# Start of an AdaLN block: first batch's input transposed into four banks, its modulation on two engines, key weight's high parts on ScalarE

## The chip, the cores and the metric

The kernel runs on one core of a Trainium2 chip. The metric is the device time of one execution in microseconds (us); the time before is the median of three runs. The engines are named as in the profile: PE is TensorE (PEld its weight loads), DVE VectorE, ACT ScalarE, POOL GpSimd and SP SyncE, which here only issues DMAs.

## What is computed

The reference is an AdaLN transformer block in float32: four batches of 512 rows and 512 columns, linear attention with 16 heads, and a gated feed-forward part with a Walsh-Hadamard transform. Cut to what matters:

```python
mod = (silu(c) @ wmod).reshape(4, 6, 1, 512)
sa, ca, ga, sb, cb, gb = (mod[:, i] for i in range(6))
ga, gb = (sign(g) * maximum(abs(g), 0.25) for g in (ga, gb))
h = layernorm(x) * (1 + ca) + sa
# attention: q, k, v = h @ w.T + b per head, qp = elu(q)+1, kp = elu(k)+1
kv = einsum('bhsd,bhse->bhde', kp, v)
z = einsum('bhsd,bhd->bhs', qp, kp.sum(axis=2))
attn = einsum('bhsd,bhde->bhse', qp, kv) / (z + 1e-6)
x = x + ga * (attn @ o_w.T + o_b)
h = layernorm(x) * (1 + cb) + sb
hidden = fwht(silu(h @ W1.T) * (h @ W3.T))
x = x + gb * (hidden @ W2.T)
```

## The kernel before

Every large matmul works on operands split into a high and a low float32r part: `x_hi` is a copy of `x` rounded to float32r, `x_lo` is `x - x_hi`, and three matmuls (hi times hi, hi times lo, lo times hi; `three`, lines 545 to 547) replace one. So each operand costs two more passes of other engines: a copy (mostly ScalarE) and a subtraction (GpSimd or VectorE). In the profile's names, `w_hi`, `w_lo` are the weights' parts, `h_hi`, `h_lo` those of the modulated, transposed layer norm.

A batch has four row tiles of 128 (`TT`) and four column tiles of 128 (`KT`), the contraction steps kt 0 to 3. Stages run per batch b: key, value and query projections (`project_tile`), the key-value product, normaliser, attention and output projection of the batch before; the feed-forward part follows for all batches. The order on each engine is written out by hand, engine by engine, with semaphores between them; nothing is scheduled. Each engine executes its instructions in the order of the program.

The change concerns the start. SyncE issues, in this order, `c`, the first two sections of `wmod` with x of batch 0 between them, the key weight into `raw0` (line 451), `kb_bc`, the value weight in 16 pieces (line 389), two biases, `wmx`; then it waits until all key transposes are done (`k_tr`) and issues the query weight into `raw0` in 16 pieces. Meanwhile the shift and scale of the modulation are made: TensorE multiplies `cT` with `wm` (line 676), ScalarE copies the rows out (`mr`, line 940), TensorE turns them into columns with 16 matmuls of 4 columns (line 682) and VectorE writes them to `modc` (lines 1228, 1230). VectorE normalises batch 0 in place in `xa` (line 1086).

Then x of batch 0 is transposed on TensorE (four transposes of 128 by 128 per kt, line 585) into the two banks `tr` in turn, kt 2 and 3 after ScalarE's modulation has read kt 0 and 1. ScalarE modulates (`modulate`: bank to `val`, line 853, then `val` to `h_hi`, line 843), GpSimd subtracts (`h_lo`, `to_lo`, line 1477). The key weight, whose banks are `k_bank`, is transposed by TensorE too (`key_weight`, line 694); VectorE casts each kt to `w_hi` (line 1110) and subtracts to `w_lo` (line 1112), both from the bank. The first key tile needs, for each kt, `w_ready` and `split_lo` (in `project_tile`). Behind the key weight VectorE adds the key bias (line 1135), makes kp (line 1149), transposes the value weight (line 1104) and subtracts for it (line 1116).

Of the kernel before, what the change touches and what calls it, by code (L numbers as in the profile page):

```python
# [26 lines left out]
P = 128  # L27
# [20 lines left out]
def build(nc, x, q_w, q_b, k_w, k_b, v_w, v_b, o_w, o_b, W1, W2, W3, c, wmod, out):  # L48
# [5 lines left out]
    with ctx:  # L54
# [149 lines left out]
        k_bank = [bank[6], bank[7], bank[4], bank[5]]  # L204
# [19 lines left out]
        g_ps, col_ps, sel_ready, cT_zero = sem("g_ps"), sem("col_ps"), sem("sel_ready"), sem("cT_zero")  # L224
        k_tr, ld_k = sem("k_tr"), [sem(f"ld_k{k}") for k in range(KT)]
# [51 lines left out]
        for kt in range(KT):  # L277
            use(tr_at, ("h", 0, kt))
            use_split(("h", 0, kt), act_at)
# [69 lines left out]
        def att_banks(g):  # L349

            return (kv_bank[0], kv_bank[1]) if g % 2 else (zb, ab)

# [31 lines left out]
        def _(sp):  # L384
# [75 lines left out]
            sp.wait_ge(tr_full, tr_at[("h", 0, KT - 1)] + 1)  # L460
# [81 lines left out]
        def _(pe):  # L542
# [45 lines left out]
            def project_tile(kind, b, t):  # L588
# [6 lines left out]
                for kt in range(KT):  # L595
                    if t == 0 and b == 0:
                        pe.wait_ge(w_ready, KT * w + kt + 1)
                    if t == 0 and kind in ("k", "o"):
                        pe.wait_ge(split_lo, split_at[("h" if kind == "k" else "a", b, kt)] + 1)
# [88 lines left out]
            def key_weight(kt):  # L688

                pe.wait_ge(ld_k[kt], 16)  # L690
                if kt == 3:
                    pe.wait_ge(mod_ready, 2)
                for o in range(KT):
                    mm = nc.tensor.transpose(k_bank[kt][:, o * P:(o + 1) * P], raw0[:, o, kt * P:(kt + 1) * P], ident[:, :])
                mm.then_inc(k_tr, 1)
# [10 lines left out]
            transposes("h", 0, xa, range(2))  # L706
# [5 lines left out]
            transposes("h", 0, xa, range(2, 3))  # L712
            key_weight(0)
            transposes("h", 0, xa, range(3, 4))
            for kt in range(1, KT):
                key_weight(kt)
# [119 lines left out]
        def _(act):  # L836
# [109 lines left out]
            modulate("h", 0)  # L946
# [112 lines left out]
        def _(dve):  # L1059
# [46 lines left out]
            def key_weight(kt):  # L1106

                ps = k_bank[kt][:, :]
                dve.wait_ge(k_tr, kt + 1)
                nc.vector.tensor_copy(w_hi[KW][:, kt, :], ps).then_inc(w_hi_done, 1)  # L1110
                dve.wait_ge(w_hi_done, kt + 1)
                nc.vector.tensor_tensor(w_lo[KW][:, kt, :], ps, w_hi[KW][:, kt, :].bitcast(F32), ALU.subtract).then_inc(w_ready, 1)
# [158 lines left out]
            modulation(1, bank[5][:, KT * NB:], 1.0)  # L1271
            for kt in range(KT):
# [154 lines left out]
        def _(pool):  # L1427
# [69 lines left out]
            for kt in range(KT):  # L1497
                to_lo(("h", 0, kt))
# [93 lines left out]
```

## Time and profile before

| | us |
|---|---|
| median of 3 runs | 861.44 |
| lowest and highest run | 860.98, 864.0 |
| the profiled execution | 862.31 |
| its span | 860.6 |
| PE busy in it | 812.6 |

The span is what the trace covers, from the first to the last instruction; all times of the rows count from its start. A busy PE isn't PE at its peak: the granted clock (PEclk, 1.00 is full) says at which of its two levels TensorE runs. Starts and ends of one engine's operations can overlap a little, since they are pipelined.

### The profile page before, as it was taken

Reading aid. Unit: us, or ns where it says so; the run is one execution under the profiler, and the core shown is the slowest. Engines: PE = TensorE matmul, PEld = TensorE weight load, DVE = VectorE, ACT = ScalarE, POOL = GpSimd, SP = SyncE. Lnnn points to the kernel's source line nnn. Section 1 sums busy time; section 2 is a strip of 40 time slices with the busy share of each in tenths; the row PEclk is TensorE's granted clock in tenths of the full one; section 3 lists DMA queues with packets and bytes.
Section 4 is the critical chain, followed back from the end, with each engine's and each line's share of the span. In section 5 each row is a group of like instructions: output and inputs, shape, how many; then the busy total and the mean of one; then the engine's idle time right before and its main releaser. Section 6 shows DMA issues by size and latency. Waiting matters only on the chain.

```text
span 860.6 us, 10704 instructions
## 1 busy us (share of the span) xinstructions
PE 812.6 (94%) x3609; PEld 649.4 (75%) x3609; DVE 421.9 (49%) x651; ACT 282.9 (33%) x453; POOL 372.5 (43%) x289
## 2 busy tenths in 40 slices
PE   6896998998999899999999999999999999999997
PEld 3773676776778578778888888888888888888885
DVE  4877455656667746534434334334434434443333
ACT  3546545455456334422212212122112112211111
POOL 4346224734745755655325424522532542442232
PEclk8999998999999999999999999999999999999999
DMA  8854411621454245111101101100200200000112
GB/s 238 179 134 151 119 50 49 195 62 50 139 123 142 97 155 129 23 39 24 26 25 23 27 26 19 30 24 10 39 11 18 44 0 24 0 0 1 49 53 94
DMA packets 134907, 56.86 MB, mean 66 GB/s; under 512 B 113484, under 2 KB 115536, under 8 KB 134872
## 3 DMA queue, kind: packets, MB, share of 16 engines
q1 hardware_dynamic: 134872, 56.42, 25.2%
q8 instruction: 19, 0.31, 0.1%
q14 instruction: 16, 0.13, 0.1%
HBM read 43.79 MB, written 12.60 MB: 66 GB/s over the span
## 4 chain that ended last, share of the span: by engine, by line
PE 81%; DVE 7%; ACT 4%; issue 3%; POOL 2%; DMA 2%; SPq 1%; POOLq 0%; DVEq 0%; ACTq 0%
PE bank L545 25%; PE bank L546 25%; PE bank L547 25%; PE bank L585 1%; PE bank L648 1%; DVE c_tr L1122 1%; DVE c_lo L1127 1%; DMA w_hadamard_scratch<-c_tr 1%; PE bank L676 1%; PE bank L661 1%; DMA wm<-in_L_wmod_dram 1%; ACT val L853 1%; DVE val L1149 1%; POOL h_lo L1477 1%; POOL f_lo L1461 1%
## 5 line engine op out<-in xcount | busy, mean ns | idle before, releaser
L378 POOL TENSOR_TENSOR x1res<-x1res,ot 128x512 f32<-128x512 f32 x126 | 163.1, 1295 | 204.4 <-DVE ot L1388 193.9
L545 PE MATMUL bank<-h_hi,f_hi 128*128 128x512 f32 x512 | 202.0, 395 | 2.1 <-POOL h_lo L1477 1.4
L547 PE MATMUL bank<-h_hi,f_lo 128*128 128x512 f32 x512 | 201.4, 393 | 0.0
L546 PE MATMUL bank<-h_lo,f_hi 128*128 128x512 f32 x512 | 201.4, 393 | 0.0
L1388 DVE TENSOR_TENSOR ot<-bank,gb_bc 128x512 f32<-128x512 f32 x128 | 87.9, 691 | 97.2 <-POOL x1res L378 59.9
L1402 DVE TENSOR_TENSOR hid<-bank,gate 128x512 f32<-128x512 f32 x64 | 44.2, 691 | 169.5 <-PE bank L547 166.0
L1030 ACT ACTIVATE gate<-bank 128x512 f32<-128x512 f32 x64 | 38.2, 597 | 235.8 <-PE bank L547 235.8
L545 PEld LDWEIGHTS bank<-h_hi,f_hi 128*128 128x128 f32 x512 | 96.5, 188 | 24.9 <-POOL h_lo L1477 2.2
L547 PEld LDWEIGHTS bank<-h_hi,f_lo 128*128 128x128 f32 x512 | 96.5, 189 | 21.8
L546 PEld LDWEIGHTS bank<-h_lo,f_hi 128*128 128x128 f32 x512 | 96.6, 189 | 21.6
L1035 ACT ACTIVATE hd_hi<-hid 128x512 fp32r<-128x512 f32 x64 | 40.5, 632 | 188.4 <-DVE hid L1402 188.4
L545 PE MATMUL bank<-f_hi,hd_hi 128*128 128x512 f32 x256 | 100.1, 391 | 1.1 <-DVE hd_lo L1404 1.1
L547 PE MATMUL bank<-f_hi,hd_lo 128*128 128x512 f32 x256 | 99.8, 390 | 0.0
L546 PE MATMUL bank<-f_lo,hd_hi 128*128 128x512 f32 x256 | 99.7, 389 | 0.0
L1461 POOL TENSOR_TENSOR f_lo<-ftr,f_hi 128x1024 fp32r<-128x1024 f32 x15 | 36.4, 2429 | 107.0 <-ACT f_hi L920 107.0
L1404 DVE TENSOR_TENSOR hd_lo<-hid,hd_hi 128x512 fp32r<-128x512 f32 x64 | 46.3, 724 | 44.7 <-ACT hd_hi L1035 44.7
L1477 POOL TENSOR_TENSOR h_lo<-val,h_hi 128x512 fp32r<-128x512 f32 x32 | 40.9, 1289 | 39.1 <-ACT h_hi L843 38.6
L545 PEld LDWEIGHTS bank<-f_hi,hd_hi 128*128 128x128 f32 x256 | 48.1, 188 | 11.7 <-DVE hd_lo L1404 1.6
L546 PEld LDWEIGHTS bank<-f_lo,hd_hi 128*128 128x128 f32 x256 | 48.1, 188 | 10.1
L547 PEld LDWEIGHTS bank<-f_hi,hd_lo 128*128 128x128 f32 x256 | 48.1, 188 | 10.1
L545 PE MATMUL bank<-w_hi,h_hi 128*128 128x512 f32 x128 | 51.8, 405 | 2.4 <-DVE w_lo L1116 2.2
L546 PE MATMUL bank<-w_lo,h_hi 128*128 128x512 f32 x128 | 50.6, 395 | 0.0
(166 smaller groups left out, 1191.5 us busy)
## 6 DMA issues: line engine op xcount, KB each, us to landing
fraw<-in_L_ffn_W_dram SPq DMA_DIRECT2D x256, 32.0 KB, 1.9
wmx<-in_L_wmod_dram SPq DMA_DIRECT2D x4, 1024.0 KB, 5.1
c_raw<-in_L_ffn_W_dram SPq DMA_DIRECT2D x32, 128.0 KB, 2.9
xt<-_attn_hidden_states_dram SPq DMA_DIRECT2D x16, 256.0 KB, 2.9
w_hadamard_scratch<-c_tr SPq DMA_DIRECT2D x8, 512.0 KB, 4.2
x_scratch<-xt SPq DMA_DIRECT2D x16, 256.0 KB, 2.4
f2raw<-w_hadamard_scratch SPq DMA_DIRECT2D x8, 512.0 KB, 3.6
x1res<-x_scratch SPq DMA_DIRECT2D x4, 1024.0 KB, 7.4
```

Source lines behind the costliest of these rows:

```text
L378: eng.tensor_tensor(xr, xr, ot[:, t % 2, :], ALU.add).then_inc(added, 1)
L545: nc.tensor.matmul(o, l_hi, r_hi, start=first, stop=False)
L546: nc.tensor.matmul(o, l_hi, r_lo, start=False, stop=False)
L547: return nc.tensor.matmul(o, l_lo, r_hi, start=False, stop=last)
L585: mm = nc.tensor.transpose(tr[tr_at[key] % 2][:, t * P:(t + 1) * P], src[:, t, kt * P:(kt + 1) * P], ident[:, :])
L1030: nc.scalar.activation(gate32[:, :], gate_ps[:, :], ACT.Silu).then_inc(gate_used, 1)
L1035: nc.scalar.activation(hd_hi[:, i, :], hid32[:, :], ACT.Copy).then_inc(hid_hi, 1)
L1388: nc.vector.tensor_tensor(ot[:, t % 2, :], out_ps[t][:, :], gb_bc[:, b, :], ALU.mult).then_inc(contrib, 1)
L1402: nc.vector.tensor_tensor(hid32[:, :], up_ps[:, :], gate32[:, :], ALU.mult).then_inc(up_used, 1)
L1404: nc.vector.tensor_tensor(hd_lo[:, i, :], hid32[:, :], hd_hi[:, i, :].bitcast(F32), ALU.subtract).then_inc(hid_lo, 1)
L1461: nc.gpsimd.tensor_tensor((f1_lo, f3_lo)[which][par][:, :, :], ftr[:, :, :], (f1_hi, f3_hi)[which][par][:, :, :].bitcast(F32), ALU.subtrac ...
L1477: nc.gpsimd.tensor_tensor(lo, val_tile(key), hi.bitcast(F32), ALU.subtract).then_inc(split_lo, 1)
```

## The change

For batch 0 alone, the four transposed column tiles get a bank each (`h0_bank`: banks 2, 3, 4, 6), and `k_bank` becomes banks 7, 5, 2, 3, the last two again once kt 0 and kt 1 have been modulated. ScalarE modulates kt 0 and 2 into `lin`, VectorE kt 1 and 3 into `neg`; each casts its own to `h_hi`. The subtraction to `h_lo` is GpSimd's for kt 0, 2 and 3 and VectorE's for kt 1. The key weight's high parts are copied by ScalarE, the low parts stay with VectorE. The diff, without the new semaphores' declarations and the loop that no longer counts batch 0's tiles among the uses of `tr` and `val`:

```diff
-        k_bank = [bank[6], bank[7], bank[4], bank[5]]
+        h0_bank = [bank[2], bank[3], bank[4], bank[6]]
+        k_bank = [bank[7], bank[5], bank[2], bank[3]]
...
+        h0_tile = [lin[:, 0, :], neg[:, 0, :], lin[:, 1, :], neg[:, 1, :]]
...
-            sp.wait_ge(tr_full, tr_at[("h", 0, KT - 1)] + 1)
+            sp.wait_ge(h0_tr, KT)
             load_xa(1)
...
-                    if t == 0 and kind in ("k", "o"):
+                    if t == 0 and b == 0 and kind == "k":
+                        if kt == 1:
+                            pe.wait_ge(h0_lo_dve, 1)
+                        else:
+                            pe.wait_ge(h0_lo, max(kt, 1))
+                    elif t == 0 and kind in ("k", "o"):
...
             def key_weight(kt):
                 pe.wait_ge(ld_k[kt], 16)
-                if kt == 3:
+                if kt == 1:
                     pe.wait_ge(mod_ready, 2)
+                elif kt == 2:
+                    pe.wait_ge(h0_val, 1)
+                elif kt == 3:
+                    pe.wait_ge(h0_val_dve, 1)
...
-            transposes("h", 0, xa, range(2))
+            def first_transposes(kts):
+                pe.wait_ge(xhat_ready, TT)
+                for kt in kts:
+                    for t in range(TT):
+                        mm = nc.tensor.transpose(h0_bank[kt][:, t * P:(t + 1) * P], xa[:, t, kt * P:(kt + 1) * P], ident[:, :])
+                    mm.then_inc(h0_tr, 1)
+
+            first_transposes(range(2))
...
-            transposes("h", 0, xa, range(2, 3))
-            key_weight(0)
-            transposes("h", 0, xa, range(3, 4))
-            for kt in range(1, KT):
+            first_transposes(range(2, KT))
+            for kt in range(KT):
                 key_weight(kt)
...
             act.wait_ge(mod_ready, 2)
-            modulate("h", 0)
+            for n, kt in enumerate((0, 2)):
+                act.wait_ge(h0_tr, kt + 1)
+                nc.scalar.activation(h0_tile[kt], h0_bank[kt][:, :], ACT.Identity,
+                                     bias=modc[:, 0, kt, 0:1], scale=modc[:, 1, kt, 0:1]).then_inc(h0_val, 1)
+                act.wait_ge(h0_val, n + 1)
+                nc.scalar.activation(h_hi[:, kt, :], h0_tile[kt], ACT.Copy).then_inc(h0_hi, 1)
+            for kt in range(KT):
+                act.wait_ge(k_tr, kt + 1)
+                nc.scalar.activation(w_hi[KW][:, kt, :], k_bank[kt][:, :], ACT.Copy).then_inc(w_hi_done, 1)
...
             def key_weight(kt):
-                ps = k_bank[kt][:, :]
-                dve.wait_ge(k_tr, kt + 1)
-                nc.vector.tensor_copy(w_hi[KW][:, kt, :], ps).then_inc(w_hi_done, 1)
                 dve.wait_ge(w_hi_done, kt + 1)
-                nc.vector.tensor_tensor(w_lo[KW][:, kt, :], ps, w_hi[KW][:, kt, :].bitcast(F32), ALU.subtract).then_inc(w_ready, 1)
+                nc.vector.tensor_tensor(w_lo[KW][:, kt, :], k_bank[kt][:, :], w_hi[KW][:, kt, :].bitcast(F32), ALU.subtract).then_inc(w_ready, 1)
...
             modulation(1, bank[5][:, KT * NB:], 1.0)
+            dve.wait_ge(mod_ready, 2)
+            for n, kt in enumerate((1, 3)):
+                dve.wait_ge(h0_tr, kt + 1)
+                nc.vector.tensor_scalar(h0_tile[kt], h0_bank[kt][:, :], modc[:, 1, kt, 0:1], modc[:, 0, kt, 0:1],
+                                        ALU.mult, ALU.add).then_inc(h0_val_dve, 1)
+                dve.wait_ge(h0_val_dve, n + 1)
+                nc.vector.tensor_copy(h_hi[:, kt, :], h0_tile[kt]).then_inc(h0_hi_dve, 1)
+                if kt == 1:
+                    dve.wait_ge(h0_hi_dve, 1)
+                    nc.vector.tensor_tensor(h_lo[:, kt, :], h0_tile[kt], h_hi[:, kt, :].bitcast(F32), ALU.subtract).then_inc(h0_lo_dve, 1)
...
             rstd_of(0)
-            for kt in range(KT):
-                to_lo(("h", 0, kt))
+            for n, kt in enumerate((0, 2, 3)):
+                if kt == 3:
+                    pool.wait_ge(h0_hi_dve, 2)
+                else:
+                    pool.wait_ge(h0_hi, n + 1)
+                nc.gpsimd.tensor_tensor(h_lo[:, kt, :], h0_tile[kt], h_hi[:, kt, :].bitcast(F32), ALU.subtract).then_inc(h0_lo, 1)
```

TensorE's order between the column matmuls and the first key projection, before (a row is a line of the program, an operation with its tiles and what it waits for; `raw_86` is the key weight, `xa` the input):

```order
L585 MATMUL bank<-ident,xa 128x128 [waits val_act,xhat_ready]
L585 MATMUL bank<-ident,xa 128x128 x3
L694 MATMUL bank<-ident,raw_86 128x128 [waits ld_k0]
L694 MATMUL bank<-ident,raw_86 128x128 x3
L585 MATMUL bank<-ident,xa 128x128 [waits val_act,xhat_ready]
L585 MATMUL bank<-ident,xa 128x128 x3
L694 MATMUL bank<-ident,raw_86 128x128 [waits ld_k1]
L694 MATMUL bank<-ident,raw_86 128x128 x3
L694 MATMUL bank<-ident,raw_86 128x128 [waits ld_k2]
L694 MATMUL bank<-ident,raw_86 128x128 x3
L694 MATMUL bank<-ident,raw_86 128x128 [waits mod_ready,ld_k3]
L694 MATMUL bank<-ident,raw_86 128x128 x3
```

The same place after the change:

```order
L721 MATMUL bank<-ident,xa 128x128 [waits xhat_ready]
L721 MATMUL bank<-ident,xa 128x128 x7
L705 MATMUL bank<-ident,raw_86 128x128 [waits ld_k0]
L705 MATMUL bank<-ident,raw_86 128x128 x3
L705 MATMUL bank<-ident,raw_86 128x128 [waits mod_ready,ld_k1]
L705 MATMUL bank<-ident,raw_86 128x128 x3
L705 MATMUL bank<-ident,raw_86 128x128 [waits h0_val,ld_k2]
L705 MATMUL bank<-ident,raw_86 128x128 x3
L705 MATMUL bank<-ident,raw_86 128x128 [waits h0_val_dve,ld_k3]
L705 MATMUL bank<-ident,raw_86 128x128 x3
L547 MATMUL bank<-w_hi_49,h_hi 128x512 [waits h0_lo,w_ready,mod_ready]
```

The transposes of the input stand together, ahead of all those of the key weight, and no longer wait for a modulation; the key steps 2 and 3 wait for one instead.

VectorE's order from the modc copies to the first key tile, before:

```order
L1230 COPY modc<-bank 128x16 [waits wm_used]
L1228 TENSOR_SCALAR modc<-bank 128x16
L1110 CAST w_hi_49<-bank 128x512 [waits k_tr]
L1112 TENSOR_TENSOR w_lo_53<-bank,w_hi_49 128x512 [waits w_hi_done]
L1110 CAST w_hi_49<-bank 128x512 [waits k_tr]
L1112 TENSOR_TENSOR w_lo_53<-bank,w_hi_49 128x512 [waits w_hi_done]
L1110 CAST w_hi_49<-bank 128x512 [waits k_tr]
L1112 TENSOR_TENSOR w_lo_53<-bank,w_hi_49 128x512 [waits w_hi_done]
L1110 CAST w_hi_49<-bank 128x512 [waits k_tr]
L1112 TENSOR_TENSOR w_lo_53<-bank,w_hi_49 128x512 [waits w_hi_done]
```

And after:

```order
L1251 COPY modc<-bank 128x16 [waits wm_used]
L1249 TENSOR_SCALAR modc<-bank 128x16
L1296 TENSOR_SCALAR neg<-bank,modc 128x512 [waits h0_tr,mod_ready]
L1299 CAST h_hi<-neg 128x512 [waits h0_val_dve]
L1302 TENSOR_TENSOR h_lo<-neg,h_hi 128x512 [waits h0_hi_dve]
L1296 TENSOR_SCALAR neg<-bank,modc 128x512 [waits h0_tr]
L1299 CAST h_hi<-neg 128x512 [waits h0_val_dve]
L1133 TENSOR_TENSOR w_lo_53<-bank,w_hi_49 128x512 [waits w_hi_done] x4
```

The casts of the key weight went to ScalarE; two modulations, two casts and a subtraction came in ahead of the key weight's low parts, which are now four in a row.

ScalarE's order after the rows of `mr`, before:

```order
L853 ACTIVATE val<-bank,modc 128x512 [waits tr_full,mod_ready]
L843 ACTIVATE h_hi<-val 128x512 [waits val_act]
L853 ACTIVATE val<-bank,modc 128x512 [waits tr_full]
L843 ACTIVATE h_hi<-val 128x512 [waits val_act]
L853 ACTIVATE val<-bank,modc 128x512 [waits tr_full]
L843 ACTIVATE h_hi<-val 128x512 [waits val_act]
L853 ACTIVATE val<-bank,modc 128x512 [waits split_lo,tr_full]
L843 ACTIVATE h_hi<-val 128x512 [waits val_act]
```

And after:

```order
L964 ACTIVATE lin<-bank,modc 128x512 [waits h0_tr,mod_ready]
L967 ACTIVATE h_hi<-lin 128x512 [waits h0_val]
L964 ACTIVATE lin<-bank,modc 128x512 [waits h0_tr]
L967 ACTIVATE h_hi<-lin 128x512 [waits h0_val]
L970 ACTIVATE w_hi_49<-bank 128x512 [waits k_tr] x4
```

Two of four modulations left, and the four copies of the key weight stand behind the other two.

## Rows read from the trace of the kernel before

**Rows 1.** The page, busy time: us, share of the span, instructions.

```profile
PE 812.6 (94%) x3609; PEld 649.4 (75%) x3609; DVE 421.9 (49%) x651; ACT 282.9 (33%) x453; POOL 372.5 (43%) x289
```

**Rows 2.** Chain that ended last, 26 to 40 us: start us, us, who.

```profile
26.22 0.70 DVE w_lo L1112
...
26.96 0.50 PE bank L545
...
27.71 0.23 PE bank L547
...
39.78 0.51 PE bank L545
```

**Rows 3.** All engines in order of time: start us, us, engine, line, operation [idle before].

```profile
16.06 1.85 PE L682 MATMUL bank<-sel,mr 128*128 128x4 f32 x16
...
18.23 0.78 ACT L853 ACTIVATE val<-bank,modc 128x512 f32<-128x512 f32 x1 [2.51 <-DVE modc L1228]
...
19.16 1.09 PE L585 MATMUL bank<-ident,xa 128*128 128x128 f32 x4 [1.25 <-ACT val L853]
...
19.75 5.26 POOL L1477 TENSOR_TENSOR h_lo<-val,h_hi 128x512 fp32r<-128x512 f32 x4 [6.63 <-ACT h_hi L843]
...
20.91 0.76 ACT L853 ACTIVATE val<-bank,modc 128x512 f32<-128x512 f32 x1
...
21.75 2.77 PE L694 MATMUL bank<-ident,raw 128*128 128x128 f32 x12
...
24.16 0.78 PE L545 MATMUL bank<-w_hi,h_hi 128*128 128x512 f32 x1
```

**Rows 4.** Windows, TensorE: stretch, its us, PE busy, PEclk, DMA share, GB/s.

```profile
18.00:18.50 0.50, 0.00 (x0) 0.59 0.59 93
...
24.50:25.00 0.50, 0.50 (x3) 0.58 0.80 164
```

**Rows 5.** Groups by form, DVE, first 120 us: xcount | busy us, mean ns.

```profile
L1086 DVE TENSOR_SCALAR xa<-xa,mv,rstd 128x512 f32<-128x512 f32 x8 | 3.8, 538 | 1.1 <-POOL rstd L1471 1.1
...
L1112 DVE TENSOR_TENSOR w_lo<-bank,w_hi 128x512 fp32r<-128x512 f32 x4 | 2.8, 692 | 0.1
```

**Rows 6.** The same for ACT, first 60 us.

```profile
L940 ACT ACTIVATE mr<-bank 128x512 f32<-128x512 f32 x2 | 1.2, 597 | 9.6 <-PE bank L676 9.6
```

**Rows 7.** Order of time, DVE, 31 to 54 us.

```profile
30.74 0.69 DVE L1135 TENSOR_TENSOR lin<-bank,kb_bc 128x512 f32<-128x512 f32 x1 [1.38 <-PE bank L547]
...
32.63 0.65 DVE L1116 TENSOR_TENSOR w_lo<-wtr,w_hi 128x512 fp32r<-128x512 f32 x1
...
35.36 1.17 DVE L1116 TENSOR_TENSOR w_lo<-wtr,w_hi 128x512 fp32r<-128x512 f32 x1
...
47.14 1.30 DVE L1104 STREAM_TRANSPOSE wtr<-raw 128x512 f32<-128x512 f32 x2
...
53.47 0.40 DVE L1219 TENSOR_SCALAR gs<-gs 4x512 f32<-4x512 f32 x1
```

**Rows 8.** Order of time, POOL, from 34 us.

```profile
34.25 1.73 POOL L1477 TENSOR_TENSOR kp_lo<-val,kp_hi 128x512 fp32r<-128x512 f32 x1 [9.17 <-ACT kp_hi L843]
```

**Rows 9.** Order of time, DVE, 76 to 80 us.

```profile
76.72 1.15 DVE L1219 TENSOR_SCALAR gs<-gs 4x512 f32<-4x512 f32 x1
...
79.60 1.67 DVE L1223 SCALAR_TENSOR_TENSOR gr<-gr,gs 4x512 f32<-4x512 f32 x1
```

**Rows 10.** Order of time, the SyncE queue's DMA issues, 7 to 60 us.

```profile
7.95 3.39 SPq L451 DMA_DIRECT2D raw<-in_L_attn_k_w_dram  x4
...
13.33 10.10 SPq L389 DMA_DIRECT2D raw<-in_L_attn_v_w_dram  x16
...
24.96 13.95 SPq L389 DMA_DIRECT2D raw<-in_L_attn_q_w_dram  x16
```

**Rows 11.** DMA issues, first 60 us: KB each, median us from issue to landing.

```profile
raw<-in_L_attn_k_w_dram SPq DMA_DIRECT2D x4, 256.0 KB, 6.8
...
raw<-in_L_attn_q_w_dram SPq DMA_DIRECT2D x16, 64.0 KB, 2.5
```

More of the change, by code:

```diff
@@ L224, in build @@
         g_ps, col_ps, sel_ready, cT_zero = sem("g_ps"), sem("col_ps"), sem("sel_ready"), sem("cT_zero")
+        h0_tr, h0_val, h0_hi, h0_lo = sem("h0_tr"), sem("h0_val"), sem("h0_hi"), sem("h0_lo")
+        h0_val_dve, h0_hi_dve, h0_lo_dve = sem("h0_val_dve"), sem("h0_hi_dve"), sem("h0_lo_dve")
         k_tr, ld_k = sem("k_tr"), [sem(f"ld_k{k}") for k in range(KT)]
@@ L275, in use_chunk @@
                     use(tr_at, ("chunk", n, i))
-        for kt in range(KT):
-            use(tr_at, ("h", 0, kt))
-            use_split(("h", 0, kt), act_at)
         for b in range(NB):
@@ L1496, in _ @@
             rstd_of(0)
-            for kt in range(KT):
-                to_lo(("h", 0, kt))
+            for n, kt in enumerate((0, 2, 3)):
[4 more added lines that the diff above has]
+                nc.gpsimd.tensor_tensor(h_lo[:, kt, :], h0_tile[kt], h_hi[:, kt, :].bitcast(F32), ALU.subtract).then_inc(h0_lo, 1)
             pool.wait_ge(wm_used, 3)
```

## The prediction

> **What bounds the kernel now.** I read the page's busy times first: TensorE is busy for 812.6 us of a span of 860.6 [rows 1], so only a stretch in which TensorE waits, or runs at its lower clock, can give anything. The change touches nothing behind the first key projection, so the second view is the chain that ended last, up to 40 us [rows 2]. The reader is to see who carries the end there: ahead of the projection it is VectorE, which makes high and low part of the key weight in turn until 26.92, and only then can TensorE start the fourth contraction step (kt 3) of the first key tile, at 26.96. From there TensorE runs on; the next thing that it waits for is VectorE again, at 39.78.
>
> The third view is the order of time on all engines [rows 3]. The column matmuls end at 17.91, modc is there for ScalarE at 18.23, and ScalarE modulates four times in a row. TensorE idles for 1.25 us up to 19.16, since its two transpose banks are full until the first modulation has read one. Twelve transposes then fill 19.16 to 21.75, 0.216 each, so the last twelve, begun at 21.75, end at about 24.3, and the projection, issued at 24.16, truly starts there. The fourth view is the granted clock [rows 4]: it falls to half (1.2 of 2.4 GHz) within the half microsecond from 18.0 (a mean of 0.59), and is up again at about 24.9. So 0.216 is the price of a transpose at the half level, and 0.108 the estimate for the full one.
>
> **The change, engine by engine.** The start stays as it is: up to the modc copies the instructions are the same.
>
> TensorE: 24 transposes now follow the column matmuls with no wait for their own banks. The waits on key steps 2 and 3 are for the first modulations, over at about 19.0, and these steps' turn comes after 20.9. The key weights are all issued by 11.34 and take 6.8 us to land [rows 10, 11], so they are there. From 17.95, 24 x 0.216 = 5.2 gives an end at 23.15, if the clock stays at half. If it rises halfway through the old stretch, at 21.5, some 16 are done by then and 8 x 0.108 = 0.9 gives 22.4. Before it was 24.3. Which holds is the largest open point, taken up below.
>
> ScalarE: modulation and high part for kt 0 and 2 take from 18.23 to 20.91, as the first two do now [rows 3]. Then come four copies of key weight from PSUM, 0.60 each by ScalarE's copy from PSUM into mr [rows 6]: high parts at 21.5, 22.1, 22.7 and 23.3 (with the slow transposes 23.75).
>
> VectorE: new are two modulations from PSUM, two casts and one subtraction; the four casts of key weight go. No row shows VectorE modulating. The bounds are 0.54, the same kind with two scalars but read from SBUF (xa), and 0.69, its operation with a PSUM operand (w_lo) [rows 5]; the PSUM operand decides, so 0.69. The cast from SBUF I take at xa's 0.54, between 0.40 (gs, four partitions [rows 7]) and 0.69. Dependent operations add 0.03, independent ones start about 0.08 before the end of the one ahead. So: modulation 1 from 18.24 to 18.93, its cast to 19.50, its subtraction (two SBUF operands, 0.65 alone [rows 7]) to 20.18, modulation 3 to 20.8, second cast ready to go at 20.85.
>
> GpSimd: three subtractions of 5.26/4 = 1.3 instead of four, the first able to start at 19.75, as now [rows 3]. Here the engines meet. VectorE's w_lo from SBUF takes 1.17 at 35.36 against 0.65 at 32.63; its one-operand gs takes 1.15 at 76.72 against 0.40 at 53.47; and GpSimd's subtraction at 34.25, met by a VectorE operation on SBUF, takes 1.73 [rows 7 to 9]. The later one waits for the earlier one's end, and where GpSimd has several queued VectorE comes in between (79.60: 1.67, most of a subtraction and its own time [rows 9]). With a PSUM operand VectorE isn't held up: w_lo averages 0.69 with GpSimd at work throughout [rows 3, 5]. So VectorE's subtraction, begun at 19.53, is first; GpSimd runs 20.15 to 21.4; the second cast waits till then and ends at 21.95; GpSimd goes on to 23.2 (kt 2) and 24.5 (kt 3). The four w_lo follow from 21.95, 0.61 apart: ready at 22.6, 23.25, 23.85 and 24.5.
>
> The sum, with the clock up at 21.5: step 0 starts at 22.6, with w_lo 0. A step is three matmuls of 0.23 [rows 2], 0.69. Step 1 at 23.3, step 2 at 24.0 (h_lo there at 23.2), step 3 at 24.7. Against 26.96 that is 2.26, **2.2 us** less. With the lowest prices only TensorE is left, 22.4 + 3 x 0.69 = 24.45, 2.5 less; with the cast at 0.69 and the copies at 0.63 it is about 2.0.
>
> Does it last? The V weight's chain on VectorE, which ends at 39.78, runs off the key tiles and moves with them; its weights were issued by 23.43. What doesn't move is the SyncE queue: it issues from 13.33 to 38.9 with hardly a pause, the Q weight's 16 from 24.96 on, so an earlier end of the key transposes starts nothing earlier [rows 10]. The last of the 16 lands 2.5 us after its issue [rows 11], at 41.4; VectorE first wants it at 47.14 - 2.2 = 44.9 [rows 7]. So a shift of up to 3.5 us passes.
>
> The profiled execution took 862.31, its span 860.6: 862.31 - 2.2 = 860.1. It lies 0.87 over the median of the runs, 861.44, so for the median I forecast 859.2.
>
> **Rivals.** *The clock stays at half until 24.9.* For it: in the trace before, TensorE worked without a break from 19.16 and the clock rose only 5.7 us later; as much from 17.95 would be 23.7, not 21.5. Against it: work now goes on without a break from ahead of the fall, and before, nearly all that lay between idleness and rise was transposes, which thus did not keep the clock down. At half, the transposes end at 23.15 and a step is 2 x 0.69 = 1.38: step 0 until 24.5, step 1, in which the clock rises, until 25.4, step 3 starts at 26.1. Gain 0.9, time 860.5; a rise at 23.7 gives some 860.0.
>
> The Trainium skill, page "TensorE: Matmul & The Clock Gate", section on the PE-mode transpose, says that the full clock does not engage for transposes, as they do not count as busy in the same way. By that rule the time would be this rival's. The trace is against it in part: before the rise at 24.9 stand five us of transposes and 0.7 of matmuls.
>
> *GpSimd is first where the two meet.* VectorE's subtraction is ahead by only 0.2 us (19.53 against 19.75). If its two operations ahead take 0.15 longer each, it waits until 21.0 and ends at 21.65, modulation 3 ends at 22.3, the second cast waits for GpSimd's second to 22.9 and ends at 23.4, and the w_lo end from 24.1 to 25.9. Step 3 starts at 25.9: gain 1.0, time 860.4.
>
> *The gain is swallowed later,* by a transfer that doesn't move. The slack of 3.5 us speaks against it. Time 861.4.
>
> *Slower: the projection runs at the half level.* It now begins before the clock has risen, where before the rise came within 0.7 us of the first matmul. If it stays at half through two tiles, these take 8 x 1.38 = 11.0: 23.15 + 11.0 = 34.2, where VectorE began with the second tile at 30.74 [rows 7]. The V chain hangs on that, so nearly all of the 3.4 is lost: up to 864.8. It decides from where the rise falls behind about 27: up to there the first tile ends no later than now, at 27.94 (27.71 + 0.23 [rows 2]). Against it: TensorE's work is denser than what preceded the rise at 24.9.
>
> **The numbers.** Forecast 859.2, chance 0.45; half until 24.9 or near it, 0.25; GpSimd first, 0.12; swallowed, 0.05; slower, 0.07; 0.06 for what isn't listed. The three runs before are 3 us apart, so I add about 2 on either side of the cases from 859.2 to 860.5: 857.0 to 862.4. Half a per cent, 4.3 us, is about what a measurement of this kernel can tell from no change; no case reaches it, and I leave 0.06 for faster and 0.03 for slower.
>
> **What would show it.** In the profile after: 24 transposes in one run from 17.95; the granted clock up between 21.5 and 24.9; VectorE's second cast at 1.1 us; GpSimd's first subtraction at 1.7; the last w_lo and the last h_lo both near 24.5; step 3 at 24.7; the wait for the V weight still there, ending at 37.6. I am wrong if the clock isn't up by 22, if the cast isn't held up (then TensorE alone sets 24.45), or if the V projection's start moves less than step 3 does.

## The result, and the profile after

| | before | after |
|---|---|---|
| median of 20 runs each, us | 863.64 | 860.19 |
| lowest to highest | 860.98 to 865.04 | 857.93 to 862.13 |
| profiled execution, us | 862.31 | 859.45 |
| its span | 860.6 | 857.7 |

The ratio is 0.9962 [0.9953, 0.9972]: 3.3 us less, with an interval of 2.4 to 4.1. The forecast was 859.2 with a range of 857.0 to 862.4. The time lies 1.0 above it and within the range. Of the two numbers behind it, the gain was larger than forecast (3.3 against 2.2), and the level of before was higher: the three runs shown with the kernel, median 861.44, lay low among what are now 20. The level of before came out 2.2 higher than it was taken for and the gain 1.1 larger, and these two misses partly cancel in the time.

The page of the kernel after, busy time (us, share of the span, instructions), against [rows 1]:

```profile
PE 810.6 (95%) x3609; PEld 646.1 (75%) x3609; DVE 422.5 (49%) x652; ACT 282.1 (33%) x453; POOL 371.1 (43%) x288
```

TensorE has as many matmuls and 2 us less busy time, VectorE 0.6 us more. That says only that nothing large moved. The stretch in question is read in order of time on all engines (start us, us, engine, line, operation, and the idle time before), against [rows 3]:

```profile
17.37 0.17 DVE L1249 TENSOR_SCALAR modc<-bank 128x16 f32<-128x16 f32 x1
17.57 0.78 ACT L964 ACTIVATE lin<-bank,modc 128x512 f32<-128x512 f32 x1 [2.65 <-DVE modc L1249]
17.57 0.81 DVE L1296 TENSOR_SCALAR neg<-bank,modc 128x512 f32<-128x512 f32 x1
...
18.00 1.91 PE L705 MATMUL bank<-ident,raw 128*128 128x128 f32 x16
...
18.41 0.43 DVE L1299 CAST h_hi<-neg 128x512 fp32r<-128x512 f32 x1
18.87 0.69 DVE L1302 TENSOR_TENSOR h_lo<-neg,h_hi 128x512 fp32r<-128x512 f32 x1
...
19.09 3.02 POOL L1533 TENSOR_TENSOR h_lo<-lin,h_hi 128x512 fp32r<-128x512 f32 x2 [6.63 <-ACT h_hi L967]
19.48 0.81 DVE L1296 TENSOR_SCALAR neg<-bank,modc 128x512 f32<-128x512 f32 x1
...
20.24 2.04 ACT L970 ACTIVATE w_hi<-bank 128x512 fp32r<-128x512 f32 x4
20.32 0.66 DVE L1299 CAST h_hi<-neg 128x512 fp32r<-128x512 f32 x1
20.90 2.47 DVE L1133 TENSOR_TENSOR w_lo<-bank,w_hi 128x512 fp32r<-128x512 f32 x4
...
21.68 0.47 PE L547 MATMUL bank<-w_hi,h_hi 128*128 128x512 f32 x1 [1.76 <-DVE w_lo L1133]
...
22.07 1.30 POOL L1533 TENSOR_TENSOR h_lo<-neg,h_hi 128x512 fp32r<-128x512 f32 x1
...
23.84 0.39 PE L547 MATMUL bank<-w_hi,h_hi 128*128 128x512 f32 x1
```

Start at modc, ready at 17.54 (17.37 + 0.17); all distances below are from there, since the start before it differs by some tenths from one execution to the next. ScalarE and VectorE modulate side by side. The 16 key transposes are one group from 18.00 to 19.91, 0.12 each, and TensorE then stands idle for 1.76 us until VectorE's first w_lo. Before, the last twelve began at 21.75. VectorE is the bound of the first step: its modulation takes 0.81, its first cast 0.43, its second 0.66, and from 20.32 it works without a pause to 23.37, where the fourth w_lo ends, 5.83 behind modc. From step 0 on TensorE carries the chain itself: steps 0 to 3 follow one another without a wait, 2.16 us from 21.68 to 23.84, and the last w_lo and h_lo are there 0.47 before step 3 starts. GpSimd's last subtraction ends at 23.37 too, and ScalarE's last copy at 22.28. The first matmul of step 3 starts at 23.84, 6.30 behind modc; before it was 26.96, 8.76 behind 18.20 [rows 2, 3]. That is 2.46 us.

The same chain as at the end of [rows 2], the wait for the V weight, in order of time on VectorE and TensorE from 35 us:

```profile
35.79 1.46 DVE L1137 TENSOR_TENSOR w_lo<-wtr,w_hi 128x512 fp32r<-128x512 f32 x2
...
36.49 0.54 PE L547 MATMUL bank<-w_hi,h_hi 128*128 128x512 f32 x1 [2.23 <-DVE w_lo L1137]
```

What is called the V projection's start here and in the tables, as ahead of the result, is the matmul behind this wait. Counted from the first key matmul it is the 55th in both kernels: 48 belong to the four key tiles, and the six between them and the wait are the first two contraction steps of the first V tile. So the wait is for the V weight's third part. It ends 18.95 behind modc, before 21.58 [rows 2]. So 2.63 us arrive there, nothing of the gain is lost on the way, and the wait of 2.23 us for VectorE is the same as in the trace before.

Windows on TensorE (stretch, its us, PE busy, count, PEclk, DMA share, GB/s), against [rows 4]:

```profile
18.00:25.00 7.00, 5.24 (x33) 1.00 0.77 124
25.00:37.00 12.00, 9.77 (x43) 0.99 0.79 183
37.00:40.00 3.00, 3.00 (x9) 0.50 0.80 127
```

and the first of these windows in the kernel before:

```profile
18.00:25.00 7.00, 5.84 (x26) 0.51 0.75 120
```

The clock is at full level (2.4 GHz) from 18 to 25 us, where the trace before has a mean of 0.51 in the same stretch. A stretch at half level stands behind the second wait, at 37 us: TensorE had been idle for 2.23 us up to 36.49.

The books of the two profiled executions: 862.31 - 859.45 = 2.86. Of it 0.66 is modc being ready earlier (18.20 against 17.54), which no edit explains, 2.63 is the stretch from modc to the V projection, and behind that 0.43 is lost. Span less modc gives the same without the start: 842.4 before, 840.16 after, 2.24 less.

### The profile page after: what moved, and what is told of

Same layout as the page of the kernel before. It is cut to its first block, busy times and chain, and to the rows that moved or that the text cites. A ratio compares the mean times of both kernels' runs of the same rounds, so it can differ in the third digit from the quotient of the medians.

```text
span 857.7 us, 10700 instructions
## 1 busy us (share of the span) xinstructions
PE 810.6 (95%) x3609; PEld 646.1 (75%) x3609; DVE 422.5 (49%) x652; ACT 282.1 (33%) x453; POOL 371.1 (43%) x288
## 4 chain that ended last, share of the span: by engine, by line
PE 80%; DVE 8%; ACT 4%; issue 3%; POOL 2%; DMA 2%; SPq 1%; POOLq 0%; DVEq 0%; ACTq 0%
PE bank L547 25%; PE bank L549 25%; PE bank L548 25%; PE bank L655 1%; DVE c_tr L1143 1%; DMA w_hadamard_scratch<-c_tr 1%; DVE c_lo L1148 1%; DMA gb_bc<-g_scratch 1%; PE bank L668 1%; PE bank L587 1%; POOL h_lo L1508 1%; ACT val L869 1%; DVE val L1194 1%; POOL f_lo L1492 1%; DMA xa<-_attn_hidden_states_dram 1%
## 5 line engine op out<-in xcount | busy, mean ns | idle before, releaser
L549 PE MATMUL bank<-w_hi,h_lo 128*128 128x512 f32 x128 | 51.2, 400 | 0.0
```

The costliest lines, as they stand in the source:

```text
L549: return nc.tensor.matmul(o, l_lo, r_hi, start=False, stop=last)
```

## The experiments

Each kernel was compared with the kernel before on the same chip. "Step 3" and "V" are the starts of the fourth contraction step of the first key tile and of the V projection, in us behind modc, in the one profiled execution; "clock" is the mean granted clock from 18 to 25 us. No kernel leaves out any of the computation. The diffs show the operations that move; the waits that go with them, and lines taken out where an operation is put elsewhere, are left out.

| kernel | against before, us [95%] | step 3 | V | clock |
|---|---|---|---|---|
| before | | 8.76 | 21.58 | 0.51 |
| before, again | -0.6 [-1.5, +0.3] | 8.39 | 21.18 | 0.76 |
| after | -3.3 [-4.1, -2.4] | 6.30 | 18.95 | 1.00 |
| after, again | -3.5 [-4.8, -2.3] | 6.33 | 18.99 | 1.00 |
| four banks alone | -1.9 [-2.8, -0.9] | 6.98 | 19.73 | 1.00 |
| banks and shared modulation | +0.6 [-0.2, +1.4] | 8.80 | 21.57 | 0.80 |
| banks and key copies on ScalarE | +2.6 [+1.3, +3.8] | 10.74 | 23.92 | 0.85 |
| shared modulation and key copies | -1.5 [-2.6, -0.3] | 7.53 | 20.17 | 0.76 |
| key copies on ScalarE alone | -0.2 [-1.0, +0.7] | 8.93 | 21.59 | 0.76 |
| before, idle filled | -0.9 [-2.1, +0.2] | 7.50 | 20.29 | 1.00 |
| after, idle filled | -3.1 [-4.3, -2.0] | 6.28 | 18.92 | 1.00 |
| columns earlier | -3.8 [-5.2, -2.4] | 6.31 | 18.96 | 1.00 |
| V weight earlier, on after | -5.6 [-6.7, -4.4] | 6.27 | 18.03 | 1.00 |
| V weight earlier, on before | -2.7 [-3.6, -1.7] | 8.38 | 20.26 | 0.74 |

In the last two rows the matmul behind the wait is the 58th, one contraction step later than in the others. Their "V" isn't to be compared with the rows above; the section on that edit compares equal steps.

My theory is that of queues: with modc as the common starting point, each engine has a queue of work in front of step 3, the longest sets its start, and the gain comes from three edits that level the queues. The rivals were that one part alone carries the gain, and that the gain is the clock's.

**The measure against itself.** The kernel before, run as a kernel of its own.

> The kernel before as a kernel of its own: its times against the shared runs of before show what the comparison itself scatters, and its profile is a second one of before. Theory of the queues: the V projection starts 21.6 us behind modc again, and the 0.7 to 0.9 us that the change has gained beyond the trace's 2.6 are in what lies ahead of modc or behind 40 us, where this profile will be later than the first. Theory of the clock: TensorE is at half level again from about 18 to 25 us. Ratio 1.000, within 0.0015.

The ratio is 0.9993 [0.9983, 1.0003], so about 0.6 us is what the comparison shows where nothing is different. The traces differ too: V at 21.18 instead of 21.58, with the clock at 0.76 instead of 0.51 from 18 to 25. The kernel after repeated gave 0.9959 [0.9944, 0.9973]. Its span less modc is 840.05, that of before repeated 842.39: 2.34 us apart, as the first pair was 2.24 apart.

> The changed kernel once more, beside the others of this batch. Theory of the queues: the traces have the V projection's start 2.6 us earlier behind modc, so the median is 2.6 us below the kernel before. Theory of the clock (part of the first measured 3.3 us came from TensorE's clock): 3.3 us or more again.

**The first part alone.** ScalarE makes all four modulations, VectorE all four casts of key weight.

```diff
@@ ScalarE
-            for n, kt in enumerate((0, 2)):
+            for n, kt in enumerate(range(KT)):
...
-            for kt in range(KT):
-                act.wait_ge(k_tr, kt + 1)
-                nc.scalar.activation(w_hi[KW][:, kt, :], k_bank[kt][:, :], ACT.Copy).then_inc(w_hi_done, 1)
@@ VectorE, key_weight
+                dve.wait_ge(k_tr, kt + 1)
+                nc.vector.tensor_copy(w_hi[KW][:, kt, :], k_bank[kt][:, :]).then_inc(w_hi_done, 1)
@@ VectorE, the modulations of kt 1 and 3
-            for n, kt in enumerate((1, 3)):
...
@@ GpSimd
-            for n, kt in enumerate((0, 2, 3)):
+            for n, kt in enumerate(range(KT)):
```

> Four banks for batch 0's transposes and nothing else: ScalarE modulates all four tiles, GpSimd subtracts all four, VectorE makes both parts of the key weight. Theory of the queues (who has most work between modc and the first key tile sets its start): VectorE can begin on the key weight 1.1 us (full clock) to 2.2 us (half) behind modc instead of 2.9, needs 8 x 0.61 = 4.9, and GpSimd's last subtraction is unchanged at 6.8 behind modc. So step 3 starts 6.9 to 7.2 behind modc instead of 8.8 (before) and 6.3 (after): 1.6 to 1.9 us of gain, most of the whole. Theory of the clock (a good part of the 3.3 us comes from TensorE's clock, since the idle stretch before the transposes is gone): the same gain, and on top about 1 us, as in the whole change, since this part alone removes the idle stretch; the mean granted clock as high as after (0.9845 over 20 runs).

Step 3 came 6.98 behind modc, and the time fell by 1.9 us. The trace, in order of time from 20 us:

```profile
20.94 0.69 DVE L1127 CAST w_hi<-bank 128x512 fp32r<-128x512 f32 x1 [1.11 <-PE bank L702]
...
21.38 1.29 POOL L1516 TENSOR_TENSOR h_lo<-lin,h_hi 128x512 fp32r<-128x512 f32 x1 [7.71 <-ACT h_hi L964]
...
22.71 1.29 POOL L1516 TENSOR_TENSOR h_lo<-neg,h_hi 128x512 fp32r<-128x512 f32 x1
...
24.04 1.28 POOL L1516 TENSOR_TENSOR h_lo<-lin,h_hi 128x512 fp32r<-128x512 f32 x1
...
24.14 0.47 PE L547 MATMUL bank<-w_hi,h_hi 128*128 128x512 f32 x1 [0.40 <-POOL h_lo L1516]
...
25.37 1.28 POOL L1516 TENSOR_TENSOR h_lo<-neg,h_hi 128x512 fp32r<-128x512 f32 x1
...
25.46 0.47 PE L547 MATMUL bank<-w_hi,h_hi 128*128 128x512 f32 x1 [0.39 <-POOL h_lo L1516]
```

VectorE's eight key operations now start at 20.94, while the modulations still run; the next in line is GpSimd, four subtractions of 1.29 behind one another, and TensorE waits 0.4 us for each at the steps 1 to 3. So freeing the transposes from the banks is worth most of the change, and the queue that then sets step 3 is GpSimd's, the one that the shared modulation shortens.

**Without the third part.** VectorE has the two modulations and all eight operations of the key weight.

```diff
@@ ScalarE
-            for kt in range(KT):
-                act.wait_ge(k_tr, kt + 1)
-                nc.scalar.activation(w_hi[KW][:, kt, :], k_bank[kt][:, :], ACT.Copy).then_inc(w_hi_done, 1)
@@ VectorE, key_weight
+                dve.wait_ge(k_tr, kt + 1)
+                nc.vector.tensor_copy(w_hi[KW][:, kt, :], k_bank[kt][:, :]).then_inc(w_hi_done, 1)
```

> The change without its third part: VectorE again casts the key weight itself, behind its two modulations. Theory of the queues: VectorE has 3.4 us of modulation and then 8 x 0.61 = 4.9 of key weight behind modc, so step 3 starts at about 8.3 behind modc, only 0.4 us less than before. Theory of the clock: 1 us more than that, 1.4 us less than before, because four banks and no idle stretch.

Step 3 at 8.80 and 0.6 us slower, with an interval that includes no change; both theories had expected a gain. The second cast of h ends at 21.77, and the eight key operations follow until 27.06. The early banks are worth nothing when VectorE is kept from the key weight by modulations. The clock was at half level from 17.5 to 20.9 here, but VectorE worked without a pause from modc on, so that cost step 3 nothing.

**Without the second part.** ScalarE has four modulations, four casts and then four key copies.

```diff
@@ ScalarE
-            for n, kt in enumerate((0, 2)):
+            for n, kt in enumerate(range(KT)):
@@ VectorE, the modulations of kt 1 and 3
-            for n, kt in enumerate((1, 3)):
...
@@ GpSimd
-            for n, kt in enumerate((0, 2, 3)):
+            for n, kt in enumerate(range(KT)):
```

> The change without its second part: ScalarE modulates all four tiles and then copies the key weight's high parts. Theory of the queues: ScalarE is busy for 5.3 us with modulation behind modc, then 4 x 0.52, and the last low part follows at about 8.1, so step 3 starts some 8.1 to 8.2 behind modc: 0.6 us less than before. Theory of the clock: about 1.6 us less than before.

This missed by the most: 2.6 us slower. Its trace in order of time, TensorE, ScalarE and VectorE:

```profile
20.19 0.63 PE L702 MATMUL bank<-ident,raw 128*128 128x128 f32 x4 [0.34 <-ACT neg L961]
...
22.74 0.63 ACT L964 ACTIVATE h_hi<-neg 128x512 fp32r<-128x512 f32 x1
...
23.27 2.04 ACT L967 ACTIVATE w_hi<-bank 128x512 fp32r<-128x512 f32 x4
...
23.88 2.48 DVE L1130 TENSOR_TENSOR w_lo<-bank,w_hi 128x512 fp32r<-128x512 f32 x4 [5.98 <-ACT w_hi L967]
...
24.68 0.76 PE L547 MATMUL bank<-w_hi,h_hi 128*128 128x512 f32 x1 [3.86 <-DVE w_lo L1130]
...
25.24 0.63 PE L548 MATMUL bank<-w_lo,h_hi 128*128 128x512 f32 x1
```

and its windows on TensorE:

```profile
18.00:25.00 7.00, 2.80 (x22) 0.85 0.75 118
25.00:30.00 5.00, 5.00 (x13) 0.53 0.97 276
30.00:37.00 7.00, 7.00 (x32) 1.00 0.70 124
```

ScalarE comes to the key weight only at 23.27. VectorE is idle for 5.98 us, TensorE for 3.86, and the clock falls with it: the steps of the first tile take 1.28 us instead of 0.69. The price is that of the prediction's slower case, a first tile at half level, but what brings it differs: there the clock had not yet risen, here it was full and fell at 22.9, while TensorE was idle. How much of it is the clock, the next kernel tells.

**The third part alone.** The kernel before with the four casts moved from VectorE to ScalarE, behind its modulations.

```diff
@@ ScalarE
             modulate("h", 0)
+            for kt in range(KT):
+                act.wait_ge(k_tr, kt + 1)
+                nc.scalar.activation(w_hi[KW][:, kt, :], k_bank[kt][:, :], ACT.Copy).then_inc(w_hi_done, 1)
@@ VectorE, key_weight
-                dve.wait_ge(k_tr, kt + 1)
-                nc.vector.tensor_copy(w_hi[KW][:, kt, :], ps).then_inc(w_hi_done, 1)
```

> The third part of the change alone: two banks, four modulations on ScalarE, then ScalarE copies the key weight's four high parts. Theory of the queues: ScalarE is done with the modulations 5.5 us behind modc, as now, the first high part is there at 6.0 and the last low part at 8.6, about where it is before; the V projection starts 21.6 to 22 behind modc (before: 21.6), so no change or up to 0.5 us slower, plus what TensorE loses if it idles for 1.5 us ahead of the projection and comes back at half level (up to 2 us). Theory of the clock: the part has nothing for TensorE; the same as before.

Step 0 starts 6.77 behind modc, exactly as in the kernel without the second part. But here the banks are given free late, TensorE still transposes at 23.2, and the clock is full when the projection starts at 24.82. V comes at 21.59 instead of 23.92: 2.3 us for the same start of step 0, which is the price of the clock in these two executions. In time the part by itself gives nothing, 0.9998 [0.9988, 1.0008].

**Without the first part.** Two banks as before; the modulation shared and the key copies on ScalarE.

```diff
-        h0_bank = [bank[2], bank[3], bank[4], bank[6]]
-        k_bank = [bank[7], bank[5], bank[2], bank[3]]
+        h0_bank = [bank[2], bank[3], bank[2], bank[3]]
+        k_bank = [bank[6], bank[7], bank[4], bank[5]]
@@ TensorE
-            first_transposes(range(2, KT))
-            for kt in range(KT):
+            first_transposes(range(2, 3))
+            key_weight(0)
+            first_transposes(range(3, 4))
+            for kt in range(1, KT):
                 key_weight(kt)
```

> The change without its first part: two banks in turn, the third and fourth transpose wait for the modulations of the first two (one on ScalarE, one on VectorE, both over 0.8 us behind modc), modulation shared, high parts on ScalarE. Theory of the queues: VectorE's and ScalarE's work is that of after, but TensorE has its idle stretch of 1.2 us; at full clock kt 3 is there 1.3 us later than after and VectorE waits for it by some 0.2 to 0.5, at half by 1.4: gain over before 1 to 2.2 us. Theory of the clock: the idle stretch keeps the mean clock at the level of before, and the gain is at the low end, 1 us or less.

Faster by 1.5 us. VectorE's second modulation waits 1.07 us for its transposes and begins 3.10 behind modc instead of 1.94, which is the 1.2 us by which step 3 comes later than in the kernel after.

**Is it the clock?** In both kernels an idle stretch of TensorE is filled with matmuls into a free bank, whose result nobody reads.

```diff
@@ before: ahead of the transposes of kt 2
+            for t in range(3):
+                nc.tensor.matmul(bank[4][:, 0:2 * P], ident[:, :], xa[:, t, 0:2 * P], start=True, stop=True)
@@ after: ahead of the key projection
+            for t in range(6):
+                nc.tensor.matmul(pj[1][:, 0:P], ident[:, :], ident[:, :], start=True, stop=True)
```

> The kernel before, with three float32 matmuls of 256 columns (into a bank that is free) in TensorE's idle stretch of 1.2 us ahead of the third transpose, to keep it at work. They add nothing else. Theory of the clock: the idle stretch cost the clock; the mean granted clock rises by some 0.002, the transposes of the key weight come at 0.107 instead of 0.213 us, VectorE starts on it 0.9 us earlier, and the time falls by about 1 us. Theory of the queues: the work of VectorE is what it was and the clock falls as often as before; no change, or 0.2 us more for the filling itself.

> After, with six float32 matmuls of 128 columns in TensorE's wait of 1.8 us ahead of the first key tile (into a free bank), to keep it at work. Theory of the clock: the mean granted clock rises and the time falls by up to 1 us against after, since fewer executions start the projections at half level. Theory of the queues: within 0.3 us of after, as the key tiles are at full clock already.

Before, filled, keeps the clock at 1.00:

```profile
18.00:25.00 7.00, 6.74 (x51) 1.00 0.69 108
```

Its step 3 comes at 7.50 instead of 8.76, and V at 20.29 instead of 21.58: against the first execution of before 1.3 us of the 2.63 can be had by the clock alone, against the second, whose clock was lower for a shorter time, 0.9 of 2.2. In time it is 0.9 us, the size forecast, with an interval that includes none; the mean granted clock of its timed runs is 0.9832 against 0.9813 for before, also as forecast. After, filled, is as after. So somewhat under half of what the change moves in the trace is that TensorE makes its transposes at the full level, and the rest is the levelled queues. This rests on single traces and on a timed gain that isn't clear of zero.

The idle stretch and the fall go together in the traces. Five executions have the idle stretch of 1.25 us behind the columns (before, before again, shared modulation and key copies, key copies alone, V weight earlier on before), and in all five the clock fell within 2 us of its start. Of the nine without it, seven stay at 1.00 from 18 to 25 us; in the kernel without the second part the clock fell in a later wait, and in the one without the third part it fell at 17.5, in the middle of TensorE's work. So by these traces the change makes the fall rarer, and does not rule it out. Nor is the clock the whole of the gain: without the third part the mean granted clock of the timed runs rose too (0.9825 against 0.9810) and the time did not fall.

**Columns earlier.** The column matmuls of the first section are put between the two sections' rows.

```diff
@@ TensorE
-            for i in range(2):
-                mod_rows(wm[i], pj[i], ld_wm[i]).then_inc(wm_used, 1)
+            mod_rows(wm[0], pj[0], ld_wm[0]).then_inc(wm_used, 1)
+            pe.wait_ge(sel_ready, 1)
+            pe.wait_ge(mod_row, 1)
+            mod_columns(mr[:, 0, :], bank[5], 0)
+            mod_rows(wm[1], pj[1], ld_wm[1]).then_inc(wm_used, 1)
```

> After, with the eight column matmuls of the shift's section moved into TensorE's wait for the second section of wmod, instead of behind the first eight transposes. Theory of the queues: all that follows modc hangs on it, and these eight matmuls take 0.85 us of 1.85; modc is ready 0.85 us earlier, and the whole kernel another 0.8 to 0.9 us below after. Rival: the modulation then waits for the transposes or for ScalarE's second row copy, or GpSimd's share sets the start; gain under 0.3 us over after.

Not to be told from the kernel after: the forecast 0.8 to 0.9 us did not come, and the rival's size did. In the trace the eight columns took 1.84 us at 11.05, 0.23 each, and the second section's rows began behind them, at 12.82 instead of 10.96; modc was ready at 18.64. So what was taken from the end of the chain seems to have been put into its middle, which is not what the rival named. This one trace can't show it cleanly, since matmuls have half-level durations in it up to about 17.6, as the last section tells.

**The wait that is left.** V weight's transposes, high and low parts moved ahead by one or two places, into the idle time of VectorE (1.43 us up to 24.80) and of ScalarE.

```diff
@@ VectorE
             for kt in range(KT):
                 key_weight(kt)
+            weight_transpose(VW, 0)
+            weight_transpose(VW, 1)
...
                     if b == 0:
-                        weight_transpose(VW, t)
-                        if t >= 1:
-                            weight_to_lo(VW, t - 1)
+                        if t < 2:
+                            weight_transpose(VW, t + 2)
+                        weight_to_lo(VW, t)
@@ ScalarE
+            weight_to_hi(VW, 0)
+            weight_to_hi(VW, 1)
...
-                    if b == 0:
-                        weight_to_hi(VW, t)
+                    if b == 0 and t < 2:
+                        weight_to_hi(VW, t + 2)
```

> After, with the value weight's two first transposes and high parts moved ahead of the first key tile, into VectorE's and ScalarE's waits (1.4 us and 3.2 us in the trace of after), the third and fourth one tile earlier too. The wait of 2.2 us ahead of the V projection is then the next thing on the path. Theory of the queues: VectorE has four operations of 0.62 less behind the second key tile, and the V projection starts right behind the key tiles: 2.0 to 2.2 us less than after, and without that idleness TensorE doesn't fall to half level there. Rival: the wait only moves on, to the query weight's DMA (the SyncE queue doesn't move): under 1 us less.

> The kernel before with the same edit as value_early: the value weight's first two transposes and high parts ahead of the first key tile, the other two one tile earlier. Theory of the queues: the wait of 2.2 us ahead of the V projection has nothing to do with the change, so the gain is the same as over after: 2.2 us below before (ratio 0.9975), and the V projection starts 20.1 us behind modc instead of 21.6 (the trace of value_early left 0.7 of the wait). Rival: in the kernel before VectorE has only 1.2 us ahead of the first key tile's bias and would be late with it; under 1 us.

TensorE's waits up to 60 us in V weight earlier on after (engine, line, waited for: us in total, times, longest):

```profile
PE bank L547 <- DVE w_lo L1135: 1.8, 1, 1.8
PE bank L547 <- DVE w_lo L1139: 0.7, 1, 0.7
```

the matmul behind the second of them:

```profile
35.94 0.50 PE L547 MATMUL bank<-w_hi,h_hi 128*128 128x512 f32 x1 [0.71 <-DVE w_lo L1139]
```

and its windows:

```profile
18.00:25.00 7.00, 5.24 (x34) 1.00 0.75 117
...
37.00:40.00 3.00, 3.00 (x16) 1.00 0.80 126
```

The wait for the V weight falls from 2.23 to 0.7, and the time is 857.95, ratio 0.9935 [0.9922, 0.9949]. It is the fastest kernel of the study, and gains 2.1 to 2.3 us more than the kernel after (5.6 against 3.5 and 3.3). The wait now stands one contraction step later, ahead of the 58th matmul instead of the 55th, so its end at 18.03 behind modc has to be set against the 58th matmul of after: 20.14 in the first execution, in which the clock fell behind the wait, and 19.80 in the second, in which it did not. That is 2.1 and 1.8 us. So most of the gain is the wait itself and needs no clock: it is there against an execution without a half level too. On the kernel before the same edit gives 2.7 us [1.7, 3.6], and its 58th matmul starts at 20.26 instead of 22.40 and 22.00, also 2.1 and 1.7 us. So this wait has nothing to do with the change; the change only stands ahead of it.

## Why the forecast came out as it did

- **Place of the gain: right.** The gain lies in the stretch from modc to the V projection, which moved by 2.63 against the 2.26 forecast at step 3; 2.46 there. What was said of its lasting held: nothing that doesn't move with the shift swallows it, and the V weight's wait moved along at its full 2.23.
- **24 transposes in one run: right. Their price: wrong.** I took 0.216 for most of them, and the rise at 21.5. In the trace after, the clock never falls there: the last 16 take 0.12 each and are over at 19.91 instead of 22.4. It cost the forecast nothing, because step 0 hung on VectorE in both. That is partly luck: TensorE's forecast end of 22.4 was only 0.2 ahead of step 0 at 22.6, and a miss the other way would have counted.
- **VectorE's modulation: mis-sized.** 0.81 measured, outside my bounds of 0.54 and 0.69. Its other terms came out shorter: the cast of h 0.43 against 0.54, the second, held up by GpSimd, 0.66 against 1.1.
- **ScalarE's copies** from PSUM came 0.51 apart (2.04 for four) instead of 0.60 and never set anything.
- **The meeting of VectorE and GpSimd: right in kind.** VectorE's subtraction was first, GpSimd's first two took 3.02 together instead of 2.6. The wait it causes for VectorE's second cast is 0.2, less than half of what I had put down.
- **The sum.** Last w_lo and last h_lo both 5.83 behind modc, forecast 6.3 (24.5 less 18.2). Step 3 starts at 6.30, forecast 6.5. As in the forecast it hangs on step 0, at 4.14 instead of 4.4, and on three steps of TensorE behind it.
- **The gain in time: 3.3 against 2.2.** The terms gave 2.63 instead of 2.26, but in the traces 0.4 of that is lost again behind the V projection. Of span less modc 2.24 and 2.34 us are gone in the two pairs of executions, which is the forecast. The other 1.0 of the timed 3.3 is in neither pair and stays open: the trace's 2.63 lies in the interval of either comparison, and the kernel before against itself shows 0.6.

**The rivals.** *The clock at half until 24.9* did not occur. The Trainium skill, page "TensorE: Matmul & The Clock Gate", section on the PE-mode transpose, says that the full clock does not engage for transposes. The traces are against it here: in the kernel after the clock stood at 1.00 through 24 of them, and in before, repeated, it rose from half to full at 22.9, where TensorE had done nothing but transposes since 18.97. *GpSimd first* didn't occur either: VectorE's subtraction began at 18.87 and GpSimd's at 19.09, the forecast margin of 0.2. *Swallowed later*: no. *Slower by the clock*: not in this kernel, but a first tile at half level was seen in the one without the second part, at a price of about 2.3 us.

What the forecast had not seen is how much hangs on the three edits being together. By the V projection's start the kernels lie at -1.9, 0.0, +2.3, -1.4, 0.0 and -2.6 us (banks; banks and share; banks and copies; share and copies; copies; all), and by the timed runs at -1.9, +0.6, +2.6, -1.5, -0.2 and -3.3. The two columns agree to 0.7 us, within the scatter of the comparison.

## What to carry to other kernels

Where several engines start from one released point and meet at one consumer, write each queue's end behind that point; an edit pays only by what it takes from the longest, and moving one piece alone can make another the longest (here 2.6 us slower) or pay nothing. An idle stretch of TensorE can cost twice, for itself and in the clock of what follows it. And look for idle time on the waited-for engine ahead of each wait: filling 1.4 us of it took off another 2.1 to 2.3 us on top of this change. When waits of two kernels are compared, count which instruction stands behind each: here an edit moved the wait by one step.

## What was not expected of the hardware

- **A clock that reads 1.00 ahead of its first entry.** In the kernel with four banks alone, in order of time and by windows:

```profile
12.05 3.89 PE L680 MATMUL bank<-wm,cT 128*32 128x512 f32 x8 [2.33 <-DMA wm<-in_L_wmod_dram]
...
15.86 1.97 PE L718 MATMUL bank<-ident,xa 128*128 128x128 f32 x8
```

```profile
12.00:16.00 4.00, 3.95 (x9) 1.00 1.15 326
16.00:18.00 2.00, 2.00 (x12) 1.00 1.05 197
```

  The eight row matmuls take 3.89 us and the first eight transposes 1.97, with a granted clock of 1.00 in the windows; in the kernel after the transposes before modc take 1.09. The clock entries of this trace begin only at 17.7 us, and the view reads 1.00 where it has none; the eight transposes behind the columns, at 19.39, take 1.07. The same stands in columns earlier and before filled, whose entries begin at 17.6 and 17.5. In V weight earlier on before the entries begin early, and the same durations (1.97 for the first eight transposes) stand with 0.50. So ahead of the first entry the durations decide, not the clock's row. In these four executions modc is ready at 19.82, 18.64, 19.99 and 20.19 instead of 17.54, from one execution to the next; part of it is a later start of the rows (12.05 against 10.96 here). How often it occurs in the timed runs is not known, and it may be a part of their scatter of 3 to 4 us.
- **VectorE's operation with two scalars takes 0.81 from PSUM** against 0.54 from SBUF [rows 5] and 0.69 for its two-operand operation with a PSUM operand.
- **The same wait, with and without a fall of the clock.** TensorE idles for 2.23 us ahead of the V projection in twelve of the fourteen profiled executions. In six the clock falls within 2 us behind it (after, before again, without the second part, without the third part, before filled, columns earlier), in the other six it stays at 1.00, among them the first execution of before and the second of after. In the profiled execution of after shown above the fall lasts 3.4 us, in which eight matmuls start 0.43 apart instead of 0.23, 1.6 us of TensorE's time. With the wait at 0.7 there was none in the two executions seen.
